# Bidirectional Mamba block with a gated FFN: three of four state groups take delta u B from TensorE and C from GpSimd

### Which function is being tuned?

```python
def _mamba(x, win, wconv, bconv, wx, wdt, bdt, Alog, Dp, wout):   # x: [8, 2048, 1024]
    u, z = split(x @ win.T)                       # 2048 channels each
    u = silu(causal_conv4(u, wconv) + bconv)
    dt, Bm, Cm = split(u @ wx.T)                  # 64, 16, 16
    delta = softplus(dt @ wdt.T + bdt)
    A = -exp(Alog)                                # [2048, 16]
    dA = exp(delta[..., None] * A)
    dBu = (delta * u)[..., None] * Bm[:, :, None, :]

    def step(h, t):
        dA_t, dBu_t, C_t = t
        h = dA_t * h + dBu_t
        return (h, einsum('bdn,bn->bd', h, C_t))
    ys = scan(step, 0, (dA, dBu, Cm))
    y = (ys + u * Dp) * silu(z)
    return y @ wout.T

xn = layernorm(x)
s = concat([_mamba(xn, forward weights), flip(_mamba(flip(xn), backward weights))]) @ wproj.T + bproj
g = silu(ffn(xn))          # 1024 -> 4096 (relu) -> 1024, ternary weights
x = x + s * g
```

### What does the change do?

Groups 1 and 2 are now treated as group 0 was: the transposed du times diagonals of B on TensorE into PSUM (with the carry from the chunk before as one more column each), the exponentials into `hb` in SBUF, and C multiplied by GpSimd in two halves. Group 3 stays as it was, with du B from GpSimd and C from VectorE. The diagonals of B of a new chunk are no longer made by ScalarE: a DRAM tile for each group is zeroed once, the rows of B are written on its diagonals by DMA, element by element (12 rows of 512), and the tile is loaded into the slot of `Bsl`. For chunk 0 VectorE makes them. `duT` gets a second buffer. The order of the work in all five programs is changed to go with this.

```diff
@@ -31,6 +31,9 @@
 YB, MU, MC, MB = 4, 5, 6, 7
+ONPE = (0, 1, 2)
+OFF = tuple(g for g in range(NG) if g not in ONPE)
+X = len(ONPE)
...
@@ -429,6 +432,7 @@
+    dg_scr = scr("dg_scr", (X, P * 2049))
...
@@ -569,8 +574,17 @@
-        def diagB_sl(j):
-            return ring5(Bsl, j * NG)
+        def diagB_sl(j, g):
+            return ring5(Bsl, j * NG + g)
+
+        def dg_tile(x_):
+
+            return dg_scr[x_, 0:P * 2048].rearrange("(p c) -> p c", p=P)
+
+        def dg_diag(x_, n):
+
+            return dg_scr[x_].rearrange("(t c) -> t c", c=2049)[:, n // 2 * 1024:n // 2 * 1024 + 1024] \
+                .rearrange("t (k m c) -> m k t c", k=4, m=2)[n % 2, :, :, 0]
...
@@ -728,37 +752,40 @@
-            def b_of_group0(s, p_):
+            def times_b(s, g, p_):
                 j, et = divmod(s, NET)
-                pi = 2 * s * NG + p_
+                G = s * NG + g
+                pi = 2 * G + p_
                 o = (pi % 2) * 1024
                 cr = carried(s)
-                taken_out(pe, "duT", s)
-                if et == 0:
+                if g == ONPE[0]:
+                    taken_out(pe, "duT", s)
+                if et == 0 and p_ == 0:
                     if j == 0:
-                        pe.wait_ge(diagB0_done, 2)
+                        pe.wait_ge(diagB0_done, 2 * ONPE.index(g) + 2)
                     else:
-                        pe.wait_ge(diagB_done, 16 * j)
+                        q = j * NG + g
+                        pe.wait_ge(ld_B[q % 5], b_turn(q))
                 if pi >= 2:
...
                     pe.wait_ge(free[2 * pi + 1], uses[2 * pi + 1])
-                if cr:
+                if cr and g == ONPE[0]:
                     pe.wait_ge(acar_done, fix_no(s) + 1)
...
                         mm = pe.matmul(out=ps[:, o + n * TC + k * P:o + n * TC + (k + 1) * P],
-                                       lhsT=duT[:, k * P:(k + 1) * P],
-                                       rhs=diagB_sl(j)[:, i * P:(i + 1) * P],
+                                       lhsT=ring(duT, s, 2)[:, k * P:(k + 1) * P],
+                                       rhs=diagB_sl(j, g)[:, i * P:(i + 1) * P],
                                        start=(k == 0), stop=(k == 3 and not cr))
...
                         t0 = o + n * TC + first(s)
+                        a0 = GN * g + 2 * p_ + n
                         mm = pe.matmul(out=ps[:, t0:t0 + 1], lhsT=ident[:],
-                                       rhs=acar_sl(s)[:, 2 * p_ + n:2 * p_ + n + 1],
-                                       start=False, stop=True)
+                                       rhs=acar_sl(s)[:, a0:a0 + 1], start=False, stop=True)
                 mm.then_inc(b_product, 1)
...
@@ -784,7 +811,8 @@
                               rhs=ring(uring, s, UR), start=True, stop=False).then_inc(dskipped, 1)
-                    pe.wait_ge(c0_done, 2 * s + 2)
+                if g in ONPE:
+                    pe.wait_ge(pc_done, pc_no(G, 1))
                 else:
...
@@ -899,15 +927,17 @@
                 more = s + 1 < NSTEP
-                b_of_group0(s, 1)
+                times_b(s, 0, 1)
                 if s in (1, 2):
...
                         turn_x(i, MB)
+                times_b(s, 1, 0)
                 if s >= 1:
...
                 if more:
-                    turn_du(s + 1, coming(s, 14))
+                    turn_du(s + 1, None)
                 units(s, 0)
+                times_b(s, 1, 1)
                 if s + 2 < NSTEP:
...
@@ -917,18 +947,20 @@
                     dt_b_c(jd, MB)
+                times_b(s, 2, 0)
+                sum_states(G0)
                 units(s, 1)
+                times_b(s, 2, 1)
                 units(s, 2)
-                sum_states(G0)
                 total(s, "2")
-                sum_states(G0 + 1)
                 if more:
                     project("z", s + 1, MU)
+                sum_states(G0 + 1)
                 for a, bk in zip(us, (MC, MB)):
...
                 if more:
-                    b_of_group0(s + 1, 0)
+                    times_b(s + 1, 0, 0)
                 sum_states(G0 + 2)
...
@@ -1091,19 +1111,20 @@
                     act.wait_ge(far_set, s + 1)
-                    if G >= 4:
-                        act.wait_ge(y_summed, G - 3)
+                if g in ONPE and ns[0] == 0 and G >= 4:
+                    act.wait_ge(y_summed, G - 3)
                 for n in ns:
...
                     col = half * 256 + et * NS + g * GN + n
-                    if g == 0:
+                    if g in ONPE:
                         dst = ring(hb_sl(G), n, GN)
...
                     act.activation(out=dst, in_=ring(delta, s, 3), func=AF.Exp,
-                                   scale=A_sb[:, col:col + 1]).then_inc(exp_done, 1)
+                                   scale=A_sb[:, col:col + 1]) \
+                        .then_inc(exp_hb if g in ONPE else exp_ps, 1)
...
@@ -1210,31 +1232,32 @@
                 evac(s, "0")
+                if s == 1:
+                    act.wait_ge(diagB0_done, 2 * X)
                 if s in (1, 2):
...
                         put_x(i)
-                decay(G0 + 1, 0, 1)
+                decay(G0 + 1, 2, 3)
                 if more:
-                    put_du(s + 1, newb)
+                    put_du(s + 1, None)
+                decay(G0 + 2, 0, 1)
                 keep_carry(G0)
-                decay(G0 + 1, 2, 3)
                 evac(s, "1")
                 sweep(s, "1")
-                decay(G0 + 2, 0, 1)
                 if s + 2 < NSTEP:
                     delta_exp(s + 2)
-                evac(s, "1b")
                 for a in us:
...
                     put_dbc(jd)
+                decay(G0 + 2, 2, 3)
+                evac(s, "1b")
                 keep_carry(G0 + 1)
-                decay(G0 + 2, 2, 3)
+                if more:
+                    decay(G0 + 4, 0, 1)
                 decay(G0 + 3, 0, 1)
                 evac(s, "2")
-                if oldb is not None:
-                    diag_b(oldb, 1)
                 sweep(s, "2")
...
@@ -1246,12 +1269,10 @@
                 if more:
-                    decay(G0 + 4, 0, 1)
-                if newb is not None:
-                    diag_b(newb, 0)
+                    decay(G0 + 4, 2, 3)
                 sweep(s, "3b")
                 if more:
-                    decay(G0 + 4, 2, 3)
+                    decay(G0 + 5, 0, 1)
...
@@ -1292,6 +1313,17 @@
+            def diag_b0(g):
+                complete(dve, "u", 2 * g + 1)
+                for pr in range(2):
+                    n0 = GN * g + 2 * pr
+                    dve.tensor_mul(
+                        out=diagB_sl(0, g)[:, pr * 1024:(pr + 1) * 1024]
+                        .rearrange("p (k n t) -> p k n t", k=4, n=2),
+                        in0=ident[:].unsqueeze(1).unsqueeze(1).broadcast_to([P, 4, 2, P]),
+                        in1=bT.rearrange("p (k n) -> p k n", k=4)[:, :, n0:n0 + 2]
+                        .unsqueeze(3).broadcast_to([P, 4, 2, P])).then_inc(diagB0_done, 1)
+
             def delta_u(s):
...
@@ -1305,11 +1337,12 @@
                     h, a = h[:, ::-1], a[:, ::-1]
-                dve.wait_ge(exp_done, 2 * pi + 2)
-                if g == 0:
-                    dve.wait_ge(b_product, 2 * s + p_ + 1)
+                if g in ONPE:
+                    dve.wait_ge(exp_hb, 2 * bp_no(G, p_))
+                    dve.wait_ge(b_product, bp_no(G, p_))
                     d0, d1 = h, a
                 else:
+                    dve.wait_ge(exp_ps, 2 * b_no(G, p_))
                     if not carried(s):
...
@@ -1455,13 +1484,11 @@
                 total(s, "2")
-                times_c(G0 + 1)
                 if s < NQ:
...
                 total(s, "3")
-                times_c(G0 + 2)
                 units(s, 3)
...
@@ -1531,18 +1558,18 @@
-            def times_c0(s, h_):
-                G = s * NG
-                q = s // NET * NG
+            def times_c(G, h_):
+                s, g = divmod(G, NG)
+                q = s // NET * NG + g
                 pool.wait_ge(scanned, 2 * G + h_ + 1)
...
                     if carry_out(s):
-                        pool.wait_ge(carry_a, 3 * out_no(s) + 1)
+                        pool.wait_ge(carry_a, 3 * out_no(s) + g + 1)
                     if s % NET == 0:
...
                                 in1=ring5(Csl, q)[:, h_ * 1024:(h_ + 1) * 1024]) \
-                    .then_inc(c0_done, 1)
+                    .then_inc(pc_done, 1)
...
@@ -1593,33 +1619,24 @@
                         .rearrange("(r c) -> r c", c=4 * D)).then_inc(st_cast[m], 16)
+                drip(G0 + 1)
+                times_c(G0, 0)
                 if more:
...
                         carry_in(s + 1)
-                else:
-                    pool.wait_ge(c_done, c_no(G0 - 1))
-                times_b(G0 + 2, 1)
-                add_carry(s, 2, 0, 1)
-                drip(G0 + 1)
-                times_c0(s, 0)
-                times_c0(s, 1)
```

(129 more changed lines are left out.)

3 lines of the change are left out of this document (2 added, 1 removed).

### What did one profiled run look like?

The page is one execution under the profiler, slowest core; times in us unless marked ns, Lnnn a source line. Parts: engine busy times, 40 slices in busy tenths (PEclk is TensorE's granted clock), DMA queues, the critical chain, the costliest instruction groups (busy, mean ns, idle before and its releaser), DMA issues.

```text
span 3186.7 us, 48595 instructions; the slowest of 8 cores (3161.1 to 3186.7 us)
## 1 busy us (share of the span) xinstructions
PE 2384.1 (75%) x12100; PEld 1081.7 (34%) x12100; DVE 3010.0 (94%) x2003; ACT 2565.4 (81%) x4366; POOL 2383.9 (75%) x1745
## 2 busy tenths in 40 slices
PE   5566777777776677777878878787878878687786
PEld 2222332333332233233333333333333333333332
DVE  4699998999999999999999999999999999999997
ACT  3578998889998999978888888878897777766672
POOL 1478876777777888788887777787788887777773
PEclk9778998899987888789999999999999989898997
DMA  9568776655774545522242222322232243644434
GB/s 192 169 149 193 167 162 163 146 141 156 188 192 118 152 117 146 169 83 89 80 128 85 94 83 84 123 86 88 81 115 87 85 139 102 198 123 159 133 115 129
DMA packets 324302, 415.05 MB, mean 130 GB/s; under 512 B 75456, under 2 KB 249920, under 8 KB 312512
## 3 DMA queue, kind: packets, MB, share of 16 engines
q1 hardware_dynamic: 300288, 376.65, 39.5%
q0 software_dynamic: 22736, 34.90, 7.6%
q10 hardware_dynamic: 1008, 0.40, 0.1%
HBM read 378.35 MB, written 76.81 MB: 143 GB/s over the span
## 4 chain that ended last, share of the span: by engine, by line
DVE 32%; issue 24%; PE 21%; ACT 16%; DMA 4%; DVEq 1%; POOL 1%; SPq 1%; ACTq 0%; POOLq 0%
DVE hb L1318 21%; ACT ps L1105 6%; DVE hb L1337 6%; PE ps L791 4%; PE ps L817 4%; PE ps L669 4%; ACT hb L1105 2%; PE ps L843 2%; DMA wp_scr<-ev 2%; DVE yb L1344 1%; PE ps L752 1%; PE ps L806 1%; PE ps L952 1%; DMA win<-win_sl_f 1%; ACT arena L1152 1%
## 5 line engine op out<-in xcount | busy, mean ns | idle before, releaser
L1529 POOL TENSOR_TENSOR hb<-du,Bsl 128x1024 bf16<-128x1024 bf16 x768 | 1631.4, 2127 | 321.5 <-DVE hb L1337 231.0
L1318 DVE TENSOR_TENSOR_SCAN hb<-ps,hb 128x1024 bf16<-128x1024 f32 x768 | 1716.4, 2272 | 21.7 <-ACT ps L1105 20.9
L1105 ACT ACTIVATE ps<-delta,A_sb 128x512 f32<-128x512 bf16 x1536 | 990.2, 683 | 155.5 <-DVE hb L1318 151.9
L791 PE MATMUL ps<-hb,ident 128*128 128x512 bf16 x2048 | 584.6, 419 | 509.5 <-DVE hb L1337 474.6
L1318 DVE TENSOR_TENSOR_SCAN hb<-hb,ps 128x1024 bf16<-128x1024 bf16 x256 | 580.7, 2268 | 9.9 <-PE ps L752 6.8
L1543 POOL TENSOR_TENSOR hb<-hb,Csl 128x1024 bf16<-128x1024 bf16 x256 | 537.8, 2121 | 36.3 <-ACT hcar L1111 35.6
L1337 DVE TENSOR_TENSOR hb<-hb,Csl 128x2048 bf16<-128x2048 bf16 x384 | 515.0, 1341 | 51.4 <-ACT hcar L1111 33.2
L669 PE MATMUL ps<-xn,win 128*128 128x512 bf16 x1920 | 503.7, 410 | 20.9 <-ACT duT L1028 16.6
L791 PEld LDWEIGHTS ps<-hb,ident 128*128 128x128 bf16 x2048 | 186.9, 102 | 759.8 <-issue 616.8
L1105 ACT ACTIVATE hb<-delta,A_sb 128x512 bf16<-128x512 bf16 x512 | 331.1, 709 | 0.0
L817 PE MATMUL ps<-xn,slab 128*128 128x512 bf16 x1024 | 270.2, 411 | 33.9 <-ACT big L1125 33.9
(11 more groups left out here) (108 smaller groups left out, 2612.6 us busy)
## 6 DMA issues: line engine op xcount, KB each, us to landing
win<-winq SPq DMA_DIRECT2D x208, 256.0 KB, 2.8
arena<-w1t_sl SPq DMA_DIRECT2D x64, 512.0 KB, 6.6
slab<-w1q SPq DMA_DIRECT2D x32, 1024.0 KB, 4.9
arena<-w2t_sl SPq DMA_DIRECT2D x64, 512.0 KB, 5.8
slab<-w2q SPq DMA_DIRECT2D x32, 1024.0 KB, 5.2
slab<-wp_scr SPq DMA_DIRECT2D x24, 1024.0 KB, 5.1
Csl<-bc_scr SPq DMA_DIRECT2D x32, 512.0 KB, 9.1
y_scr<-yb SPq DMA_DIRECT2D x128, 128.0 KB, 2.9
```

What stands on the lines that cost most here:

```text
L791: mm = pe.matmul(out=bank(YB), lhsT=ident[:], rhs=ring(hb_sl(G), n, GN), start=False, stop=(g == NG - 1 and n == GN - 1))
L1105: act.activation(out=dst, in_=ring(delta, s, 3), func=AF.Exp, scale=A_sb[:, col:col + 1]).then_inc(exp_done, 1)
L1318: dve.tensor_tensor_scan(out=h, data0=d0, data1=d1, initial=0.0, op0=ALU.mult, op1=ALU.add).then_inc(scanned, 1)
L1529: pool.tensor_mul(out=hb_half(G, h_).rearrange("p (n t) -> p n t", n=2), in0=ring(du, s, 2).unsqueeze(1).broadcast_to([P, 2, TC]), in1=rin ...
```

### How long did it take before?

| | before |
|---|---|
| time, median of 3 runs | 3184.95 us (3184.46 to 3214.58) |
| the profiled execution's own time / its span | 3188.27 us / 3186.7 us |
| busy: VectorE, ScalarE | 3010.0 us (94%), 2565.4 us (81%) |
| busy: TensorE, its weight loads | 2384.1 us (75%), 1081.7 us |
| busy: GpSimd | 2383.9 us (75%) |
| mean granted TensorE clock of the slowest core | 0.896 |
| scans from 2000 to 2400 us | 105 + 36, eight per step |
| DMA, bc_scr<-dbc, 16 KB | 2.4 us from issue to landing |

### What was expected?

VectorE was taken as the limit, TensorE as the next: about 21.8 us per step late instead of 22.7, early ScalarE's floor at 92% of the present. That saves some 4%, 125 us, giving 3060 us, range 2960 to 3190.

### Did it help?

New time over old: 1.2232, so slower.

| | before | after |
|---|---|---|
| time, median | 3185.89 us | 3913.81 us (3875.35 to 3931.86) |
| ratio | 1 | 1.2232, 95% interval 1.2128 to 1.2335 |
| profiled execution: own time / span | 3188.27 / 3186.7 us | 3875.35 / 3873.8 us |
| mean granted TensorE clock | 0.896 | 0.853 |

The kernel became 22% slower, far outside the range that was given. By these the change costs 3873.8 - 3186.7 = 687 us.

What follows compares the result with a forecast made beforehand.

Steps and rivals of the forecast that it cites:

- VectorE's relief: On VectorE, two of three multiplications by C per step go: 2 x 1.34 = 2.7 us per step, 343 us in all.
- GpSimd's load: GpSimd swaps four products with B per step for four with C, about 2.12 us per half; load stays about 17 us.
- TensorE as the next limit, 21.8 us per step: New matmuls and carry columns raise TensorE from 17.9 to about 21.2 us per step; late steps take about 21.8 us.
- TensorE's waits ahead of the sums: TensorE's idle time before the sums of the states, 197.2 us in 1200, is what the new work fills.
- The case for slower: Diagonals' DMAs cost 20 us at seven chunk boundaries each, TensorE's order 0.5 us per step: near 3240 us; slower 0.15.
- The clock: A higher granted TensorE clock, now 0.84 to 0.94, with a busier TensorE would give more gain; no size given.

### Why was the prediction wrong?

**The main cause.** The kernel got 22% slower (median 3913.81 against 3185.89 us, profiled execution 3875.35 us) through the new order of waits, not through the amount of work that was moved. TensorE sums group 0, which waits for GpSimd's product by C, ahead of a unit of matmuls and of the product with B that VectorE's next scan needs; ScalarE's carry copy of group 1 (the last column of its states, kept for the next chunk) stands behind the evacuation of that unit; and GpSimd waits for this copy before it multiplies by C. So TensorE, ScalarE, GpSimd and, through its scans, VectorE wait for each other in a ring. With a unit and a product with B on TensorE moved ahead of the sum of group 0, and a unit ahead of that of group 2, and nothing else changed, the kernel took 3459.98 us. With GpSimd not waiting for the copies (the carry into the next chunk is then left out) it took 3462.32 us. With TensorE's order changed, ScalarE's copies and its exponentials of group 3 made earlier, and the element-wise DMAs left out it took 3229.25 us, 1.4% above the kernel before. In profiled spans that is 647 of 687 us. Left out alone the DMAs gave 62.5 us, and beside the new orders some 97 us, an estimate from the four long boundary steps without and with them, 195.0 and 98.4 us; so some 550 to 585 us of the 647 are the order.

**VectorE's relief: right.** The prediction took 343 us of products by C off VectorE. Their busy time fell from 515.0 to 161.0 us. This relief did not come out whole: the multiplication delta u went from 451 to 778 ns each in the mean and the cap on the softplus from 284 to 1259 ns, 42 and 55 us in all. They met GpSimd's products: the 29 multiplications (of 128) that began with one under way took 2.01 us in the mean, the other 99 0.42 us. Before, GpSimd waited for the cap ahead of a product with B, and no cap met one; the change took this wait out.

**GpSimd's load: right, and beside the point.** It was to stay about the same; it fell from 2383.9 to 2298.9 us. But the work changed its kind. Before, the larger part were products with B made ahead of the scans; now it is products by C, made between a scan and a sum, each of which waits for what was just computed and has someone waiting for it. GpSimd's idle time ahead of these was 1373 us.

**TensorE as the next limit, 21.8 us per step: the step that failed.** The prediction added TensorE's new matmuls to its busy time (17.9 plus 3.3 us) and took the largest sum of an engine, plus a little, for the length of a step. The price of the matmuls was right, as TensorE's busy time grew by 371.6 us, 2.9 us per step. What failed is that waits were left out of the length of a step: outside the two chunks without carry copies the steps took 30.7 us in the mean. It even counted TensorE's waits ahead of the sums as room that the new work fills. They grew instead, from 509.5 us before to 828.1 us, since what they wait for now comes from a later and longer chain. TensorE was busy 71% of the span, VectorE 72%; no engine was the limit. That the load was not to blame is seen without any experiment: the 31 steps of the two chunks that make no carry copies have all the new matmuls and took 734 us against 719 before. With the sums moved back the kernel did the same work 415 us faster.

**The case for slower: right in kind, wrong in size.** It named TensorE's order with 0.5 us per step, and 20 us at each of seven boundaries for the diagonals. The loss was 687/128 = 5.4 us per step in all, and of this the diagonals are 62.5 us, some 20 at three boundaries. (The 3240 us that it gave is also not the sum of its terms: 7 x 20 and 128 x 0.5 us on 3060 are 3264.) The order was thus taken at a tenth of what it cost, because it was priced as a short wait of TensorE by itself and not as a ring. The diff, read for what each engine's next wait depends on, shows the sign of it: the sum of group 0 went from behind the units of slots 1 and 2 to ahead of both. That 20 us came out at three boundaries is luck in part: no row had priced it, and what it cost was set by other DMAs, of weights and stored results, that stood behind twelve issues of 31 to 41 us in all.

**The clock: wrong.** The prediction named a higher granted clock from a busier TensorE as a way to a shorter time. It fell, from 0.896 to 0.853. In a step of 34 us TensorE stood 4.86 us waiting for GpSimd. The next matmuls ran at a granted clock of 0.50, the 1.2 GHz level: four of them took 1.86 us and the eight of the unit 3.58 us, against 1.02 and 1.89 us in the same step later at 1.00. That is some 2.5 us more, and it happens again at the sum of group 2 in the same step (3.82 us of waiting, then 1.86 and 3.62 us at 0.50). The Trainium skill, "TensorE: Matmul & The Clock Gate", section "HAM oscillation — how this bites in real kernels", describes the same pattern, in which the work after each long wait starts at the lower clock; the trace agrees. With TensorE's order mended the mean clock was 0.901.

**What stays open.** Even with the waits reordered and the diagonals left out the change gains nothing (1.4% slower), although VectorE's busy time is 208 us under that of before. Its waits ahead of the scans of group 3 are 244.8 us there, 155.4 of them for GpSimd's product with B and its carry, the rest for exponentials. That kernel leaves out part of the result; of those that compute the whole block the fastest variant of the change took 3421.06 us. The new orders with the DMAs kept, an order in which the last waits go too, and a cheaper way to the diagonals were not tried.

### What carries over to other kernels?

When work moves to another engine, don't add busy times only: write down for each wait what it waits for and what stands behind it on the same engine, and look for a ring over two or three engines. In this kernel it paid to put a consumer of fresh data (a sum) behind the instructions that others need, and a copy that others wait for ahead of an evacuation that itself has to wait. If all engines turn out less busy, and the engines named in the last column of the groups form a circle, suspect the order; a swap of a few calls on one engine (216 and 415 us here) tests it.

### What did the runs show of the hardware?

- VectorE's product by C hardly advanced while a GpSimd product that had begun before it ran. With the copies decoupled, TensorE's order changed and the DMAs left out, the 91 that began so took 3.09 us in the mean, the 31 that began first 1.20 us; one that started 0.09 us after GpSimd's ended 1.08 us after GpSimd's end at 1869.06 us. The cap, a VectorE operation of 284 ns before, took up to 6.87 us in the changed kernel: that one began at 544.40 us and ended at 551.26, after three GpSimd products back to back, the last of which ended at 551.10. The scans, with one operand in SBUF and one in PSUM, stayed at 2.27 to 2.29 us in the mean in every run. The Trainium skill, "SBUF — State Buffer", section "Who interferes with whom", says that a VectorE instruction with two SBUF inputs contends with a GpSimd instruction that reads SBUF, and that the one that comes second blocks; the trace agrees for the product.
- The issue of a DMA that writes 512 elements of 2 bytes to scattered places held the queue engine for 2.84 us (median of 84), where most of the ordinary DMAs around it took 0.3 to 0.6 us. Its 84 issues are 234 us of the queue's time.
